# A recommendation tower: dots one sample at a time, a section later, in halves; picked columns copied in four pieces; transposes of an idle matrix first

## The diff under test

`DUO` goes from 2 to 1, so in all blocks a matmul of the dots takes one sample (32 columns) where it took two (64 columns, of whose result half was of use). The buffer for the pairs, the mask and the zeros that are loaded become half as large. Ahead of the picks come 18 transposes of the identity matrix whose results nobody reads. A section now turns two steps before its dots, the dots go in two halves with pieces of the layers and turns between them, and the layers of a tile come one section later. ScalarE copies the picked columns of a quarter in four pieces (two halves of the samples, two of the row) behind four consecutive steps, where it made two copies in a row. VectorE's order of work follows TensorE's.

```diff
--- before.py
+++ after.py
@@ -62,7 +62,7 @@
 
 GROUP = P // FIELDS
 BLOCK_GROUPS = BLOCK // GROUP
-DUO = 2
+DUO = 1
 UPPER = FIELDS // 2
 QUARTERS = 4
 COLS = UPPER // QUARTERS
@@ -79,6 +79,10 @@
 
 RING = 8
 RING_SAMPLES = RING * BLOCK
+
+LATER_PIECES = 4
+
+IDLE_TURNS = 18
 
 
 def build(nc, tables, rows, picked, picks, row_of, kept, zeros, w1, dense, b1, w2, b2, w3, y):
@@ -207,6 +211,10 @@
         def before2(t):
             return t * n2
 
+
+        def later_pieces(quarters):
+            return 1 + (quarters - 1) * LATER_PIECES
+
         @block.sync
         def _(sp):
             def load_part(i):
@@ -305,22 +313,25 @@
                         if split is low:
                             last_one.then_inc(hot_used, 1)
 
-            def dots(b):
-                pe.wait_ge(xt_ready, STEP_OF[first_gather(b) + BLOCK_QUADS - 1] + 1)
-                if b % QUARTER_BLOCKS == 0:
-                    pe.wait_ge(later_ready, b // QUARTER_BLOCKS + 1)
-                if b == 0:
-                    pe.wait_ge(last_picked_ready, 1)
-                if b >= 2:
-
-                    pe.wait_ge(pairs_ready, b - 1)
+            def dots(b, half):
+
+                if half == 0:
+                    pe.wait_ge(xt_ready, STEP_OF[first_gather(b) + BLOCK_QUADS - 1] + 1)
+                    if b % QUARTER_BLOCKS == 0:
+                        pe.wait_ge(later_ready, later_pieces(b // QUARTER_BLOCKS + 1))
+                    if b == 0:
+                        pe.wait_ge(last_picked_ready, 1)
+                    if b >= 2:
+
+                        pe.wait_ge(pairs_ready, b - 1)
+                groups = range(half * BLOCK_GROUPS // 2, (half + 1) * BLOCK_GROUPS // 2)
                 if TILE_OF[b] == last:
-                    for g in range(BLOCK_GROUPS):
+                    for g in groups:
                         last_one = group_dots(b, g, dots_ps[b % 2])
                 else:
 
                     wide = DUO * FIELDS
-                    for g in range(BLOCK_GROUPS):
+                    for g in groups:
                         for h in range(HALVES):
                             for u in range(GROUP // DUO):
                                 first = b % RING * BLOCK + g * GROUP + u * DUO
@@ -328,7 +339,8 @@
                                 last_one = nc.tensor.matmul(
                                     dots_ps[b % 2][u * wide:(u + 1) * wide, g * wide:(g + 1) * wide],
                                     ins, ins, start=(h == 0), stop=(h == HALVES - 1))
-                last_one.then_inc(dots_done, 1)
+                if half == 1:
+                    last_one.then_inc(dots_done, 1)
 
             def group_dots(b, g, bank):
                 for h in range(HALVES):
@@ -421,6 +433,9 @@
 
             pe.wait_ge(ident_ready, 1)
             turning = iter(range(len(STEPS)))
+
+            for _ in range(IDLE_TURNS):
+                nc.tensor.transpose(turned_ps[0][:, 0:P], ident[:, UPPER:], ident[:, UPPER:])
             for part in range(n_parts):
                 pick(part)
                 if part in EARLY_PARTS:
@@ -432,34 +447,47 @@
                     turn(i)
                     return i + 1 < len(STEPS) and STEPS[i + 1][1] <= first_gather(b) + BLOCK_QUADS
 
+            def layers_piece(b, half):
+
+                for t in range(last - 2):
+                    behind = b - FIRST_BLOCK[t + 1]
+                    if behind == 1 and half == 0:
+                        lay_out(t)
+                    if behind == 2:
+                        for n in range(half * n1 // 2, (half + 1) * n1 // 2):
+                            layer1(t, n)
+                    if behind == 3:
+                        layer2(t, half, all_chunks)
+                    if behind == 4 and half == 0:
+                        layer3(t)
+                if b == BLOCKS - 3:
+                    if half == 0:
+                        lay_out(last - 2)
+                    else:
+                        for n in range(n1):
+                            layer1(last - 2, n)
+                if b == BLOCKS - 2:
+                    layer2(last - 2, half, all_chunks)
+                    if half == 1:
+                        lay_out(last - 1)
+                        layer3(last - 2)
+
+
             for b in range(BLOCKS - 1):
+                turn_next(b)
                 more = turn_next(b)
-                if b > 0:
-                    dots(b - 1)
+                for half in range(2):
+                    if b > 0:
+                        dots(b - 1, half)
+                        layers_piece(b, half)
                     more = more and turn_next(b)
-                for t in range(last - 1):
-                    if b == FIRST_BLOCK[t + 1]:
-                        lay_out(t)
-                    if b == FIRST_BLOCK[t + 1] + 3:
-                        layer3(t)
-                    if b == FIRST_BLOCK[t + 1] + 2:
-                        layer2(t, 0, all_chunks)
-                        more = more and turn_next(b)
-                        layer2(t, 1, all_chunks)
-                    if b == FIRST_BLOCK[t + 1] + 1:
-                        for n in range(n1):
-                            if n == n1 // 2:
-                                more = more and turn_next(b)
-                            layer1(t, n)
-                if b == BLOCKS - 2:
-                    lay_out(last - 1)
                 while more:
                     more = turn_next(b)
 
             b = BLOCKS - 1
-            layer3(last - 2)
             turn_next(b)
-            dots(b - 1)
+            for half in range(2):
+                dots(b - 1, half)
             layer1(last - 1, 0)
             turn_next(b)
             last_dots(0, 1)
@@ -552,7 +580,7 @@
                 act.wait_ge(hot_used, (t + 1) * CHUNKS)
                 nc.scalar.copy(later[:, h, t, :], picked_ps[t % 2][h][:, :]).then_inc(picked_ready, 1)
 
-            def copy_later(quarter, first, end):
+            def copy_later(quarter, h, first, end, begin, samples):
 
                 act.wait_ge(picked_ready, HALVES * end if end < N_PICKED else HALVES * N_PICKED - 1)
                 if end == N_PICKED:
@@ -560,12 +588,10 @@
                 if quarter * QUARTER_BLOCKS >= RING:
 
                     act.wait_ge(dots_done, (quarter + 1) * QUARTER_BLOCKS - RING)
-                to = quarter * P % RING_SAMPLES
-                for h in range(HALVES):
-                    last_one = nc.scalar.copy(
-                        xt[:, h, to:to + P, len(FETCHED) + first:len(FETCHED) + end],
-                        later[:, h, first:end, quarter * P:(quarter + 1) * P].rearrange("p t s -> p s t"))
-                return last_one
+                begin += quarter * P
+                to = begin % RING_SAMPLES
+                return nc.scalar.copy(xt[:, h, to:to + samples, len(FETCHED) + first:len(FETCHED) + end],
+                                      later[:, h, first:end, begin:begin + samples].rearrange("p t s -> p s t"))
 
             for part in range(SPLIT_SLOTS):
                 split_high(part)
@@ -581,7 +607,8 @@
                     copy_turned(copied)
                     copied += 1
 
-            copy_later(0, 0, N_PICKED - 1)
+            for h in range(HALVES):
+                copy_later(0, h, 0, N_PICKED - 1, 0, P)
             act.wait_ge(hot_used, N_PICKED * CHUNKS)
             sums = picked_ps[(N_PICKED - 1) % 2][0]
             nc.scalar.copy(xt[:, 0, 0:P, FIELDS - 1], sums[:, 0:P]).then_inc(later_ready, 1)
@@ -590,8 +617,10 @@
                 copy_turned(i)
                 for quarter in range(1, SAMPLES // P):
 
-                    if i == STEP_OF[first_gather(quarter * QUARTER_BLOCKS - 1) + 1] + 1:
-                        copy_later(quarter, 0, N_PICKED).then_inc(later_ready, 1)
+                    piece = i - STEP_OF[first_gather(quarter * QUARTER_BLOCKS - 1)] - 1
+                    if 0 <= piece < LATER_PIECES:
+                        half, h = divmod(piece, HALVES)
+                        copy_later(quarter, h, 0, N_PICKED, half * P // 2, P // 2).then_inc(later_ready, 1)
 
         @block.vector
         def _(dve):
@@ -691,18 +720,25 @@
             dve.wait_ge(kept_loaded, 16)
             dve.wait_ge(dense_loaded, 16)
             dve.wait_ge(weights_loaded, 16 * weight_dmas)
-            for b in range(BLOCKS):
-                if b > 0:
-                    keep_pairs(b - 1)
-                for t in range(last):
-                    if b == FIRST_BLOCK[t + 1]:
+            for b in range(1, BLOCKS - 2):
+                for t in range(last - 1):
+                    if b == FIRST_BLOCK[t + 1] + 1:
                         add_dense(t)
+                    if b == FIRST_BLOCK[t + 1] + 4:
+                        store_y(t)
+                keep_pairs(b - 1)
+                for t in range(last - 2):
+                    if b == FIRST_BLOCK[t + 1] + 2:
+                        relu1(t)
                     if b == FIRST_BLOCK[t + 1] + 3:
```

(11 more changed lines are left out.)

## The program it belongs to

```python
e = jnp.stack([tbl_0[ids[:, 0]], ..., tbl_31[ids[:, 31]]], axis=1)   # 512 x 32 x 256, float32
dots = jnp.einsum('bnd,bmd->bnm', e, e)
z = dots[:, iu, ju]                      # pairs i < j: 496 values
h = jnp.concatenate([z, dense_ctx], axis=1)          # 512 x 512
h = jnp.maximum(h @ W_top1 + b_top1, 0.0)            # 512 x 512
h = jnp.maximum(h @ W_top2 + b_top2, 0.0)            # 512 x 256
y = h @ W_top3                                       # 512 x 1
```

## Where the time went without the edit

| what | value |
| --- | --- |
| time, median of 3 runs | 165.64 us (164.72 to 166.56) |
| time of the profiled execution | 167.12 us |
| span of the profiled execution | 165.3 us |
| TensorE matmul / weight load busy | 143.6 us / 123.9 us |
| ScalarE / VectorE busy | 78.1 us / 61.4 us |
| GpSimd busy | 101.5 us |
| dots line (L328): busy; idle before it; of that for ScalarE's copies | 32.4 us; 9.8 us; 8.1 us |
| mean granted TensorE clock | 0.969 |

### Its profile

How to read it: one execution, slowest core, us unless ns; L and a number is a source line. 1 busy time by engine, 2 the same in 40 slices (tenths; PEclk the granted TensorE clock), 3 DMA queues, 4 the chain that set the end, 5 groups by cost and what they waited for, 6 DMA issues and landing times.

```text
span 165.3 us, 5158 instructions
## 1 busy us (share of the span) xinstructions
PE 143.6 (87%) x2228; PEld 123.9 (75%) x2228; DVE 61.4 (37%) x133; ACT 78.1 (47%) x181; POOL 101.5 (61%) x110
## 2 busy tenths in 40 slices
PE   0598999999999879489999939999967999997984
PEld 0476788888888668387999838799947799975772
DVE  0394988787774111102121301114120211230342
ACT  3734885599872922833333491431474342312300
POOL 4777777777777777777777777777777750000000
PEclk9999999999999999969999996999997899999999
DMA  3999999997339964334333433433433330000000
GB/s 96 270 306 381 319 377 393 374 369 262 111 105 340 410 190 114 112 99 111 115 99 103 120 98 101 114 110 95 115 111 101 103 120 3 4 4 4 4 4 2
DMA packets 10488, 25.92 MB, mean 157 GB/s; under 512 B 3041, under 2 KB 3297, under 8 KB 9954
## 3 DMA queue, kind: packets, MB, share of 16 engines
q0 software_dynamic: 4992, 13.64, 27.2%
q1 hardware_dynamic: 5474, 11.96, 20.7%
HBM read 25.59 MB, written 0.00 MB: 155 GB/s over the span
## 4 chain that ended last, share of the span: by engine, by line
PE 76%; ACT 9%; DMA 6%; issue 4%; SPq 3%; DVE 1%; ACTq 0%
PE dots_ps L328 19%; PE turned_ps L281 14%; PE h_ps L382 13%; PE laid_ps L300 12%; PE dots_ps L300 9%; DMA picks_sb<-picks 6%; ACT xt L565 6%; PE laid_ps L370 5%; ACT xt L521 3%; PE dots_ps L337 2%; SPq L217 2%; PE dots_ps L382 1%; PE turned_ps L382 1%; PE h_ps L416 0%; DVE hot L605 0%
## 5 line engine op out<-in xcount | busy, mean ns | idle before, releaser
L267 POOL DMA_INDIRECT x<-tables,rows_sb x104 | 100.8, 969 | 32.8 <-issue 28.6
L521 ACT COPY xt<-turned_ps 128x256 f32<-128x256 f32 x90 | 28.7, 379 | 54.3 <-PE turned_ps L281 54.3
L328 PE MATMUL dots_ps<-xt 128*64 128x64 f32 x896 | 32.4, 236 | 9.8 <-ACT xt L521 8.1
L328 PEld LDWEIGHTS dots_ps<-xt 128*64 128x64 f32 x896 | 30.2, 149 | 12.6 <-ACT xt L521 9.5
L281 PE MATMUL turned_ps<-ident,x 128*128 128x128 f32 x208 | 33.2, 288 | 1.2 <-ACT xt L521 1.2
L629 DVE COPY_PREDICATED pairs<-kept_sb,dots_ps 128x512 f32<-128x512 int32 (+3 forms) x17 | 11.3, 668 | 49.0 <-PE dots_ps L328 41.6
L281 PEld LDWEIGHTS turned_ps<-ident,x 128*128 128x128 f32 x208 | 23.9, 145 | 5.8 <-ACT xt L521 2.1
L605 DVE TENSOR_SCALAR hot<-picks_sb,row_of_sb 128x512 fp32r<-128x512 int16 x48 | 23.0, 506 | 10.2 <-PE laid_ps L300 2.8
L545 ACT CAST high<-loads 128x512 fp32r<-128x512 f32 x24 | 15.0, 623 | 12.2 <-DMA loads<-picked 11.9
L300 PE MATMUL dots_ps<-hot,high 128*128 128x512 f32 x48 | 14.3, 423 | 5.8 <-DVE hot L605 5.8
L382 PE MATMUL h_ps<-z,loads 128*128 128x128 f32 (+1 forms) x176 | 15.4, 253 | 1.5 <-issue 1.5
(11 more groups left out here) (42 smaller groups left out, 82.0 us busy)
## 6 DMA issues: line engine op xcount, KB each, us to landing
loads<-picked SPq DMA_DIRECT2D x24, 256.0 KB, 7.7
pairs<-zeros SPq DMA_DIRECT2D x2, 1024.0 KB, 9.0
x<-tables,rows_sb POOLq DMA_INDIRECT x104, 3.3
dense_sb<-dense SPq DMA_DIRECT2D x1, 1024.0 KB, 4.8
loads<-w SPq DMA_DIRECT2D x1, 1024.0 KB
picks_sb<-picks SPq DMA_DIRECT2D x1, 640.0 KB, 9.8
loads<-w SPq DMA_DIRECT2D x1, 512.0 KB
picks_sb<-picks SPq DMA_DIRECT2D x1, 128.0 KB, 3.3
```

The lines of the kernel that those rows point to most:

```text
L267: nc.gpsimd.indirect_dma_start(x[:, g % X_SLOTS, :], None, tables, bass.IndirectOffsetOnAxis(rows_sb[:, g:g + 1], 0)).then_inc(gathered[g ...
L328: last_one = nc.tensor.matmul(dots_ps[b % 2][u * wide:(u + 1) * wide, g * wide:(g + 1) * wide], ins, ins, start=(h == 0), stop=(h == HALVE ...
L521: return nc.scalar.copy(xt[:, :, begin:begin + BLOCK, o * QUAD:(o + 1) * QUAD], source.rearrange("p (h s f) -> p h s f", h=HALVES, f=QUAD))
```

## Forecast, written ahead of the run

TensorE bounds the kernel behind the picks; savings of 19 us leave it about 146 of 165.3 us, but GpSimd's gathers then set the pace and cost 6, giving 152.4 us of span, about 153 us; 149.5 to 157 in 8 of 10.

## Timing with the edit

Run time went down by 5.9%.

| kernel | median us | lowest to highest | span of the profiled execution |
| --- | --- | --- | --- |
| before | 166.10 | 164.72 to 167.04 | 165.3 |
| after | 156.08 | 155.35 to 157.53 | 153.9 (time 155.75) |

The ratio is 0.941, with a 95% interval of 0.931 to 0.951: 10 us, or 6%, faster.

The account below looks back on a forecast made before the run.

Parts of the forecast that it names:

- 7 us for the waits and 1.5 us for slow work behind them: Dots waiting for ScalarE's copies: four pieces remove 7 of 8.1 us, and about 1.5 us of slow turns and layout.
- About 0.75 us less in each of 14 blocks, some 10 us: Dots, one sample at a time: 1.30 us a block instead of 2.02, some 10 us saved in 14 blocks.
- 6 are lost to the wait for gathers: TensorE behind the picks: GpSimd's gathers set the pace, so 12 us are gained and 6 lost waiting.
- The turn of the last gather of block 14: Before the closing section: this gather starts near 126.7 us, lands near 130, and a turn of 0.45 us follows.
- The pace of GpSimd: Gathers from 59.2 to 134.2 us: 61 start every 1.25 us, each landing 2.8 us later; faster TensorE doesn't hurry them.
- the 19 forecast: Closing section at the kernel's end: its 165.3 - 146.3 = 19 us stays as before.
- Idle transposes may save 1 us: Ahead of the picks: idle transposes on TensorE may save 1 us.
- The rival named, at 167 us: Dots: no overlap of 32-column loads, over 2.5 us a block, low clock; 167 us; within 1% 0.03, slower 0.02.

## Looking back

### Why the prediction came near, and where its steps were wrong

**The main cause is that TensorE no longer waits for ScalarE's long copies of the picked columns.** Before, the dots waited 8.1 us for ScalarE; three of those waits, 2.54 to 2.70 us each, stood at two copies that took 2.9 us in a row, and behind each the granted clock fell (0.57, 0.59 and 0.62 over the 4 us that followed) and the next block of dots took 2.87 to 3.30 us instead of 2.08. With the copy in four pieces as the only change the old kernel took 156.9 us, against 166.1 before and 156.1 for the whole change. The waits shrank from 8.1 to 1.9 us and the dots' busy time by 3.0 us. The forecast gave this term 7 us for the waits and 1.5 us for slow work behind them, 8.5 us together; it measured 9.2 us. This step held.

**The new order removes the same waits, so the two don't add up.** With the order and the idle transposes alone (pairs of samples, full copies in a row) the kernel took 158.2 us, and with order and pieces together (pairs of samples) 157.1: no better than the 156.9 of the pieces alone. The forecast had no term for the order. It is a second remedy for the same wait, and it has a price of its own: a second turn ahead of the first dots waits 1.6 us for ScalarE, and dots in two halves have two starts (pairs take 1.15 us a half, 2.08 us whole). One execution of each shows both sides. From the first dots to the closing section it is 89.3 us before, 79.5 with the pieces alone and 76.4 with the order alone, but with the order the first dots start at 59.3 us, with the pieces alone at 56.2.

**"About 0.75 us less in each of 14 blocks, some 10 us" is the step that failed.** The forecast took dots of one sample at a time at 1.30 us a block, a speed read off one block of the old kernel's closing section. In the changed kernel a block took (25.7 + 4.0) / 14 = 2.12 us, waits included. With pairs of samples put back in the changed kernel the time was 157.06 us: singles are worth 1.0 us, which is within the spread. Put alone into the old kernel they made it slower, 168.5 us against 166.1.

What fails is in the first place the supply of instructions. Between 58 and 79 us TensorE ran 758 matmul records and 758 weight loads, 72 a microsecond, and stood for "issue", the profile's word for a wait on nothing that it shows, 3.7 us in five gaps; with pairs those gaps were 0.0. At 1.30 us the 128 records and 128 weight loads of a block are 197 a microsecond. One block does it, from instructions that are there already, as I read it; block after block does not. Packets of the instruction queue started 3.3 to 3.9 us apart there, every gap ended 1.2 to 1.6 us after one had landed, and the gaps came 126 or 127 matmul records apart. The packets of the whole kernel went from 17 to 25, and neither data nor gathers are awaited in the gaps (with 36 gathers fewer they were 4.6 us); the queue's own timing was not varied. The sign of it stood in the trace before: the very block of 1.30 us was followed, 14 matmuls later, by a wait of 1.16 us for "issue".

Idle time is 4.0 us of the miss. The rest of it is in the busy time, 25.7 us for the 14 × 1.30 = 18.2 that the forecast implies: a half block has a start of its own (0.77 us at its fastest, so 1.5 a block), and 17 steps of 0.11 to 0.29 us stand between neighbouring records of a block, 3.5 us together, whose cause stays open.

The Trainium skill, page "Runtime: NRT & Kernel Launch", section "Instruction fetch mechanics", says that each engine refills its instruction memory in blocks of 16 KiB, 256 instructions, and that the cost of crossing a boundary is "mostly hidden". The packets agree (25 for 0.41 MB, and some 254 instructions from gap to gap); the second half doesn't hold here, where 3.7 us were not hidden.

**"6 are lost to the wait for gathers" was wrong too.** The forecast had TensorE run so far ahead that the gathers, which GpSimd starts every 1.25 us, would hold it up for 6 us. With 36 of the 104 gathers left out the changed kernel took 154.9 us, 1.2 us less, and the runs of the two overlap. In the trace one turn waits 1.40 us; the profile puts it down to a gather, but an instruction packet landed 1.37 us before that turn too, so the two causes can't be told apart there. The turn of the last gather of block 14 was forecast to be released at 130 us; TensorE came to it at 131.4 us without a wait. The pace of GpSimd itself was read rightly (the last gather starts at 134.2 us in both), and the closing section was 18.7 us for the 19 forecast.

**"Idle transposes may save 1 us" gave nothing that can be seen.** The first four pick matmuls took 1.17 us instead of 2.04, but the next ones waited for their one-hot matrices. The first turn behind the picks started between 54.3 and 55.5 us in the five traces with idle transposes and between 54.1 and 55.1 us in the three without. That term of 1 us was never measured by itself.

So 153 us was forecast and 156.1 measured, inside the range, and that is partly luck, since two wrong terms met: 9 us too much for the dots, 5 us too much for the gathers. The rival named, at 167 us, was that weight loads of 32 columns don't overlap, that dots stay above 2.5 us a block and that waits for gathers leave the clock low. Its outcome did occur with singles alone in the old kernel (168.5 us, a granted clock of 0.50 behind a wait), but not by its steps: the dots were busy 25.7 us in 14 blocks, 1.8 a block, and the waits behind which the clock fell were for instructions and for ScalarE.

What of the new order hides the copies, the two steps turned ahead or the layers a section later, wasn't separated. What holds the variants near 156 to 157 us together wasn't either; TensorE is busy 88 to 93% of the span in them.

### What to carry to other kernels

Look at a stall that several parts of a change could remove, and count it once: pieces and order were each worth 8 to 9 us alone and 9 together. Where a long copy stands between two pieces of work of the critical engine, break it, as here it cost the wait and then the lower clock. And before splitting an instruction in two to save TensorE's time, compare instructions a microsecond over a whole stretch with what the trace has shown to be sustained, and look at what follows the fast block that a price is read from; the speed of one block isn't the speed of fourteen.

### What the runs showed of the hardware

- With dots of single samples TensorE got through 72 instructions a microsecond over 21 us (58 to 79 us of the changed kernel), with gaps of 0.2 to 1.4 us; single blocks ran at 197 (128 records and 128 weight loads in 1.30 us).
- The gaps ended 1.2 to 1.6 us after a packet of 16 KB of the instruction queue had landed, and those packets started 3.3 to 3.9 us apart.
- A gap of 3.87 us (singles alone in the old kernel) brought the granted clock to 0.50 and then 0.55 until 71 us, though TensorE was busy 3.2 of 4 and 5.4 of 6 us; a gap of 1.16 us lay among them. Behind a wait of 2.55 us in the old kernel it was 0.59 over 4 us, and behind one of 2.20 us with the order alone 0.55 over 2.5 us. Behind a wait of 1.98 us in the changed kernel with pairs, and behind that of 1.36 us in the changed kernel itself, it stayed at 1.00.
- In four column groups of 32, 128 matmul records went through in 1.30 us, one started every 10 ns, while the profile shows each at 200 ns. The Trainium skill, page "TensorEngine Tiling (Array Packing)", section "Instruction Overhead", gives each matmul an overhead of about 60 cycles, by estimate 25 ns at 2.4 GHz. These records, side by side in four column groups, started closer together than that; no run here has one that stands alone.
